# Decoder layer on eight cores: attention products in two halves, other orders in the last stage's queues, one early low part on VectorE

## The edit

The attention product of a tile, 12 matmuls in one call, becomes two calls of 6, and x1's transposes stand between the halves of tile 1. The calls of the last stage stand in another order on four engines. In the first stage the rope table comes in two loads, the low part of x tile 3 is written by VectorE in place of GpSimd, and a few of the first calls change places.

The short parts as a diff (`t` of a hunk is a tile):

```diff
@@ -166,7 +166,7 @@
 key_ps = psX[:, 0:DC * CP].rearrange("p (m n) -> p m n", m=DC)
...
 w_in = {n: sem(f"in_{n}") for n in
-        (*(f"{w}{c}" for w in ("wq", "wk") for c in range(DC)), "wv", "wo", "wa", "wp", "vp", "rhs", "rope",
+        (*(f"{w}{c}" for w in ("wq", "wk") for c in range(DC)), "wv", "wo", "wa", "wp", "vp", "rhs", "rope", "rope_rest",
          "pos", "mask", "id", "cT", "cn")}
@@ -301,11 +301,13 @@
     load_xT(2)
...
     load_x(2)
-    load(rope_s[:, :, :, :], rope, "rope")
+    load(rope_s[:, :, 0:2, :], rope[:, :, 0:2, :], "rope")
     for t in range(RING, T):
...
             load_x(t)
+        if t == RING:
+            load(rope_s[:, :, 2:T, :], rope[:, :, 2:T, :], "rope_rest")
         if t in (4, 5):
@@ -485,17 +487,18 @@
     first_scale(0)
...
     xT_lo(2)
-    first_scale(1)
-    xT_lo(3)
     for i in range(1, T + 1):
...
         if i == 1:
-            first_scale(2)
+            first_scale(1)
         if i > 1 and tile(i + 2):
...
         x_lo(i - 1)
+        if i == 1:
+            first_scale(2)
+            pool.wait_ge(s["xTl_set"], 3)
         if i > 1 and tile(i + 2):
@@ -643,9 +646,11 @@
     for i in range(1, T + 1):
...
             xT_hi(i + 2)
-        if tile(i):
+        if i > 1 and tile(i):
             first_norm(i)
         x_hi(i - 1)
+        if i == 1:
+            first_norm(1)
         if i == OWN - 1:
@@ -880,6 +885,8 @@
         dve.wait_ge(s["kc_set"], t + 1)
...
             dve.wait_ge(w_in["rope"], 16)
+        if t == 2:
+            dve.wait_ge(w_in["rope_rest"], 16)
         if t >= 2:
@@ -953,10 +960,14 @@
     dve.wait_ge(s["xTh_set"], 2)
...
     x_statistics(0)
-    x_statistics(1)
     first_bias(0)
...
     k_mul(0)
+    x_statistics(1)
+    dve.wait_ge(s["xTl_set"], 2)
+    dve.wait_ge(s["xTh_set"], 4)
+    dve.wait_ge(s["K_done"], 1)
+    split_lo(xTl[:, 0, :], xt[:, 0, :], xTh[:, 0, :], "xTl_set")
     x_statistics(2)
@@ -1417,15 +1428,21 @@
             last = pe.transpose(qT_bank(t)[:, c * P:(c + 1) * P], qn[:, t % 2, c * P:(c + 1) * P], id_s[:, :])
...

-    def attention_product(t):
+    def attention_half(t, n):

...
             pe.wait_ge(s["x1_set"], t - 1)
-        product(psO2[t % 2][:, :], chunk(qTh, t % RING), chunk(qTl, t % RING), rows(mh), rows(ml), DC,
-                "ml_set" if t == 0 else None).then_inc(s["P2_done"], 1)
+        q_h, q_l = chunk(qTh, t % RING), chunk(qTl, t % RING)
+        for c in (2 * n, 2 * n + 1):
+            if t == 0:
+                pe.wait_ge(s["ml_set"], c + 1)
+            last = product(psO2[t % 2][:, :], lambda _: q_h(c), lambda _: q_l(c), lambda _: mh[:, c, :],
+                           lambda _: ml[:, c, :], 1, None, c == 0, c == DC - 1)
+        if n == 1:
+            last.then_inc(s["P2_done"], 1)

@@ -1514,13 +1531,13 @@
         for _ in range(n):
...

+    k_sum()
     key_sums()
-    k_sum()
     last_y(0)
...
     last_y(2)
+    kv_part(0)
     last_y(3)
-    kv_part(0)
     kv_part(1)
```

More of the change, by code:

```diff
@@ L506, in _ @@
             head_products(1)
+            normalise_q(0)
             head_products(2)
-            normalise_q(0)
+            normalise_q(1)
             head_products(3)
-            normalise_q(1)
             normalise_q(2)
+            second_scale(0)
             normalise_q(3)
+            second_scale(1)
             residual_mean(0)
+            second_scale(2)
             residual_centred(0)
-            second_scale(0)
             residual_mean(1)
+            residual_mean(2)
+            second_scale(3)
+            residual_mean(3)
+            third_scale(0)
             residual_centred(1)
-            second_scale(1)
-            residual_mean(2)
             residual_centred(2)
-            second_scale(2)
-            residual_mean(3)
+            residual_whole(0)
+            residual_whole(1)
+            output_scale(0)
             residual_centred(3)
[L524 to L528, removed]
             third_scale(1)
+            third_scale(2)
+            output_scale(1)
             output(0)
-            output_scale(1)
-            residual_whole(2)
-            third_scale(2)
             output_scale(2)
             third_scale(3)
+            residual_whole(2)
             output(1)
@@ L794, in _ @@
             qT_hi(1)
+            x1T_out(0)
+            qT_hi(2)
             second_variance(0)
-            qT_hi(2)
+            second_variance(1)
+            hidden(0)
+            x1T_out(1)
+            half_tanh(0)
             score_scale(0)
-            x1T_out(0)
-            second_variance(1)
-            score_scale(1)
+            distances(0)
             qT_hi(3)
[L802 to L807, removed]
             gauss(0)
-            exponent(0)
             hidden(1)
             half_tanh(1)
+            exponent(0)
+            score_scale(1)
             distances(1)
-            attT_out(0)
             gauss(1)
             x1T_out(2)
+            second_variance(2)
+            attT_out(0)
+            exponent(1)
+            hidden(2)
+            score_scale(2)
+            x1T_out(3)
+            half_tanh(2)
             second_variance(3)
-            exponent(1)
-            x1T_out(3)
+            distances(2)
             third_variance(0)
-            hidden(2)
-            quantise(0)
[L822 to L827, removed]
+            attT_out(1)
+            hidden(3)
+            score_scale(3)
+            exponent(2)
+            half_tanh(3)
+            gauss(2)
+            quantise(0)
+            distances(3)
+            gauss(3)
+            attT_out(2)
             integers_out(0)
[L829 to L832, removed]
+            exponent(3)
             third_variance(1)
-            attT_out(2)
-            exponent(3)
             quantise(1)
@@ L1144, in _ @@
             centre_keys()
+            denominators(0)
             y_out_d(1)
-            denominators(0)
             y_out_d(2)
@@ L1150, in _ @@
             inverse_denominators(1)
+            kv_mask(0)
             denominators(2)
+            kv_mask(1)
+            kv_mask(2)
+            kv_mask(3)
             inverse_denominators(2)
[L1153 to L1156, removed]
             qT_lo(0)
-            kv_mask(3)
-            inverse_denominators(3)
             m_lo(0)
@@ L1164, in _ @@
             qT_lo(1)
+            denominators(3)
             first_sum(0)
+            inverse_denominators(3)
+            first_sum(1)
             second_mean(0)
             qT_lo(2)
-            first_sum(1)
             second_mean(1)
-            first_sum(2)
-            second_mean(2)
-            qT_lo(3)
             hidden_sum(0)
@@ L1175, in _ @@
             below_window(0)
+            first_sum(2)
+            qT_lo(3)
+            hidden_sum(1)
             best_score(0)
@@ L1178, in _ @@
             inverse_sum(0)
+            second_mean(2)
+            above_window(1)
+            below_window(1)
+            best_score(1)
             attention(0)
-            hidden_sum(1)
-            second_mean_negated(0)
[L1182 to L1187, removed]
-            second_sum(0)
[L1189 to L1197, removed]
+            exponent_bias(1)
+            first_sum(3)
+            inverse_sum(1)
+            second_mean(3)
+            hidden_sum(2)
+            attention(1)
+            second_mean_negated(0)
+            above_window(2)
+            second_sum(0)
             below_window(2)
             best_score(2)
+            exponent_bias(2)
+            row_maximum(0)
+            hidden_sum(3)
+            quant_scale(0)
+            second_mean_negated(1)
+            inverse_scale(0)
+            inverse_sum(2)
             above_window(3)
-            exponent_bias(2)
+            attention(2)
             below_window(3)
+            second_sum(1)
             best_score(3)
-            second_sum(1)
-            inverse_sum(2)
+            second_mean_negated(2)
             exponent_bias(3)
-            attention(2)
             row_maximum(1)
-            scaled(0)
             quant_scale(1)
             inverse_sum(3)
-            second_mean_negated(2)
             inverse_scale(1)
@@ L1215, in _ @@
             second_sum(2)
-            second_mean_negated(3)
             row_maximum(2)
+            scaled(0)
             quant_scale(2)
@@ L1221, in _ @@
             row_maximum(3)
+            quant_scale(3)
             scaled(1)
-            quant_scale(3)
             inverse_scale(3)
             scaled(2)
+            second_mean_negated(3)
             last_half(0)
@@ L1532, in _ @@
             qn_transposes(1)
-            attention_product(0)
-            attention_product(1)
+            attention_half(0, 0)
+            attention_half(0, 1)
+            attention_half(1, 0)
+            x1_transposes(0)
+            attention_half(1, 1)
             qn_transposes(2)
-            x1_transposes(0)
-            attention_product(2)
+            score_product(0)
```

(24 more changed lines are left out.)

## What the kernel has to compute

```python
def attn(x, Wq, Wk, Wv, Wo):                 # linear attention, 16 heads of 32
    q, k, v = split_heads(x @ Wq), split_heads(x @ Wk), split_heads(x @ Wv)
    q, k = relu(rope(q, cos, sin)), relu(rope(k, cos, sin))
    vk  = einsum('bhke,bhkd->bhed', pad(v, 1.0), k)
    num = einsum('bhed,bhld->bhle', vk, q)
    return merge(num[..., :-1] / (num[..., -1:] + 1e-6)) @ Wo

def xattn(ctx, c_t, W_a, W_p, V_p):          # local window of 4 context rows
    p_t = Sq * sigmoid(tanh(c_t @ W_p.T) @ V_p.T)
    window = clip(int(p_t) - 2 + arange(4), 0, Sq - 1)
    qw = ctx[window]
    a_t = softmax(einsum('btwq,cq,btc->btw', qw, W_a, c_t)) * exp(-(window - p_t)**2 / 2)
    return einsum('btw,btwq->btq', a_t, qw)

def ffn(lhs, rhs):                           # int8 rows times int8 columns
    q_lhs, q_rhs = round(lhs / lhs_scale), round(rhs / rhs_scale)
    return (q_lhs @ q_rhs) * lhs_scale * rhs_scale

x = x + attn(layernorm(x), Wq, Wk, Wv, Wo)   # x: (2, 2048, 512)
x = x + xattn(ctx_1024, layernorm(x), W_a, W_p, V_p)
x = x + ffn(layernorm(x), rhs)
```

## Where the time went without the edit

| | us |
|---|---|
| time, median of 3 runs | 166.56 (166.44 to 166.63) |
| the profiled execution, its own time | 166.4 |
| its span, core 3, the slowest of 8 (164.0 to 164.6) | 164.6 |
| TensorE busy in the span | 155.6 (94%) |
| VectorE busy | 124.9 (76%) |
| GpSimd busy | 111.1 (67%) |
| ScalarE busy | 88.3 (54%) |
| TensorE's share of the chain that ended last | 80% |

### Profiler output for the unedited kernel

One profiled execution on the slowest core, in us unless ns is written; L12 is line 12 of the kernel. 1 busy time (PEld: TensorE's weight loads), 2 busy tenths in 40 slices (PEclk: granted clock), 3 DMA queues, 4 the chain that ended last, 5 costly groups with the idle time before them and its releaser, 6 DMA issues.

```text
span 164.6 us, 2533 instructions; the slowest of 8 cores (164.0 to 164.6 us)
## 1 busy us (share of the span) xinstructions
PE 155.6 (94%) x738; PEld 121.5 (74%) x738; DVE 124.9 (76%) x242; ACT 88.3 (54%) x202; POOL 111.1 (67%) x141
## 2 busy tenths in 40 slices
PE   7999889999999999999999999999999979799990
PEld 7877578788888888888888889787876858683330
DVE  0469899999999999999999583552678235589953
ACT  3554666776556586536244945052325146498850
POOL 1016999999999999998739574091893333074980
PEclk9999999999999999999999999999999999999998
DMA  6999992079897988930001000600000000000113
GB/s 160 203 296 328 315 291 68 2 223 204 263 202 96 334 320 225 204 117 0 4 2 3 0 0 4 60 3 0 0 0 4 0 0 0 0 0 4 65 66 127
DMA packets 11335, 17.26 MB, mean 105 GB/s; under 512 B 2793, under 2 KB 3433, under 8 KB 11322
## 3 DMA queue, kind: packets, MB, share of 16 engines
q1 hardware_dynamic: 11322, 17.10, 38.3%
HBM read 16.05 MB, written 1.05 MB: 104 GB/s over the span
## 4 chain that ended last, share of the span: by engine, by line
PE 80%; DMA 5%; SPq 3%; POOL 3%; DVE 3%; ACT 2%; issue 2%; ACTq 0%; DVEq 0%; POOLq 0%
PE bank L1238 61%; DMA xt<-in_x_T 5%; PE bank L1452 3%; PE bank L1404 2%; PE bank L1393 2%; PE bank L1330 2%; PE bank L1471 2%; SPq L270 1%; PE bank L1494 1%; SPq L281 1%; PE bank L1417 1%; POOL R L407 1%; PE bank L1515 1%; POOL R L399 1%; ACT R L543 1%
## 5 line engine op out<-in xcount | busy, mean ns | idle before, releaser
L1238 PE MATMUL bank<-wkh,R 128*128 128x512 f32 x152 | 50.9, 398 | 1.2 <-DVE R L849 1.0
L1238 PE MATMUL bank<-R 128*128 128x512 f32 x192 | 47.4, 395 | 1.0 <-POOL R L407 1.0
L1238 PEld LDWEIGHTS bank<-R 128*128 128x128 f32 x192 | 35.8, 188 | 9.7 <-issue 1.9
L1238 PEld LDWEIGHTS bank<-wkh,R 128*128 128x128 f32 x152 | 28.5, 188 | 8.7 <-POOL R L399 1.3
L1238 PE MATMUL bank<-wkl,R 128*128 128x512 f32 x76 | 29.7, 391 | 0.0
L407 POOL TENSOR_TENSOR R<-xn,R 128x512 fp32r<-128x512 f32 x16 | 21.2, 1324 | 2.9 <-ACT R L543 2.9
L399 POOL TENSOR_TENSOR R<-xt,R 128x512 fp32r<-128x512 f32 x14 | 18.1, 1296 | 4.1 <-ACT R L543 4.0
L928 DVE SCALAR_TENSOR_TENSOR R<-kr,R 128x512 fp32r<-128x512 f32 x16 | 17.0, 1061 | 4.1 <-ACT R L587 4.1
L864 DVE SCALAR_TENSOR_TENSOR bank<-wsum,st,bank 128x512 f32<-128x512 f32 x20 | 14.9, 747 | 5.1 <-PE bank L1238 5.0
L376 POOL TENSOR_TENSOR st<-st,consts 128x1 f32<-128x1 f32 x24 | 17.2, 717 | 2.2 <-ACT st L563 1.4
L390 POOL TENSOR_TENSOR kr<-kT 128x256 f32<-128x256 f32 x16 | 13.0, 811 | 6.5 <-DVE kT L872 6.5
(11 more groups left out here) (153 smaller groups left out, 278.1 us busy)
## 6 DMA issues: line engine op xcount, KB each, us to landing
xt<-in_x_T SPq DMA_DIRECT2D x16, 256.0 KB, 5.8
x_own<-in_x SPq DMA_DIRECT2D x8, 256.0 KB, 6.5
xin<-in_x SPq DMA_DIRECT2D x8, 256.0 KB, 4.6
stage_k<-in_wk SPq DMA_DIRECT2D x4, 256.0 KB, 5.4
stage_q<-in_wq SPq DMA_DIRECT2D x4, 256.0 KB, 7.1
stage_k<-in_wa_T SPq DMA_DIRECT2D x4, 256.0 KB, 5.8
wv_s<-in_wv SPq DMA_DIRECT2D x4, 256.0 KB, 5.3
stage_q<-in_rhs_T SPq DMA_DIRECT2D x4, 256.0 KB, 8.2
```

The source lines that it names most:

```text
L1238: last = pe.matmul(ps, a(c), m(c), start=opens and c == 0 and k == 0, stop=closes and c == n - 1 and k == 2)
```

## Timing with the edit

The edit saved 1.6% of the run time.

| | before | after |
|---|---|---|
| time, median, us | 166.59 (166.44 to 167.21) | 164.07 (163.95 to 164.37) |
| the profiled execution's own time, us | 166.4 | 163.95 |
| its span on the slowest core, us | 164.6 (core 3) | 162.1 (core 7) |

The ratio is 0.9844, 95% interval 0.9816 to 0.9873: 2.5 us faster. The forecast was 164.6 us.

The account below looks back on a forecast made before the run. TensorE was taken to bound the middle, so time could come only from the two ends: 166.56 - 0.5 (start) - 1.5 (last stage), about 164.6 us, 8 in 10 between 163.2 and 166.0 us.

Parts of the forecast that it names:

- The middle keeps its length: From about 30 us to 131 us TensorE hardly stops and no product is taken away, so that stretch keeps its length.
- The first stage, 0.5 us of 1.24 us of waits: At the start, TensorE's waits for two low parts, 1.24 us together, shrink by 0.5 us.
- The last stage, 1.5 us of 1.93 us of waits: In the last stage, work that stood later fills TensorE's two waits, gaining 1.5 us of 1.93 us.
- The score chains: In the last stage, tile 0's chain starts some 5 us sooner, tile 3's only 1 to 2 us sooner.
- Some of VectorE's idle time behind it goes: Behind tile 3's tanh, VectorE was busy 11.68 of 14.00 us; some of the idle 2.3 us goes.
- the filler products: Behind tile 3's score chain in the last stage, these products cost TensorE nothing.
- The strongest way to the other side, blocked score chains: Tail: ScalarE's and GpSimd's queues block score chains, losing about 1 us, 167.4 us; slower by over 0.2% had 0.09.

## Afterwards

### Why the prediction was right, with one term too large and one too small

**The main cause.** TensorE's two waits in the last stage were filled: the one for the low part of query tile 2 and the one for the transposed attention of tile 0. From the first attention product to the end of the last score product the kernel took 22.31 us before and 19.94 us after, with the same calls: 2.37 of the 2.5 us measured (ratio 0.9844, 0.9816 to 0.9873). For the first wait this is shown by moving two calls back on TensorE alone (score product 0 and the transposes of x1 of tile 1, behind attention product 2): the wait returned with 1.41 us, a shorter one came behind it, the time went back to that of before (ratio 1.0015, 0.9986 to 1.0043), and this stretch to 22.41 us. The second wait stayed away in that run, and for its share there are only the rows: from the transposes to the context product 1.56 us before, 0.43 us after, with score product 2 now ahead of both. The two calls moved alone in the kernel before were not run.

- **The middle keeps its length.** The forecast said that the long stretch of TensorE could not shrink. It held: from the first sum product to the first attention product it is 104.48 us before and 104.43 us after on the slowest cores.
- **The first stage, 0.5 us of 1.24 us of waits: this step failed in its mechanism.** VectorE took over the low part of x tile 3, the wait of 0.27 us for it went (two of the eight cores had it), and GpSimd did rotate key 0 earlier, at 15.45 us in place of 17.05 us. But the first sum product needs two low parts, and the second one, the key's, came later: it stands in VectorE's queue behind the second key's rope products, and these start 1.99 us later (17.81 to 19.80 us), behind the subtraction, another tile's statistics and a wait of 0.59 us for a scale that GpSimd makes behind that rotation. The key's low part started at 20.46 us in place of 19.19 us, the wait of 0.97 us for GpSimd became one of 1.08 us for VectorE, and the product starts at 21.19 us in place of 21.16 us. The forecast had named that low part and still counted a gain. With the first stage put back alone the kernel took 164.61 us (ratio 0.9866, 0.9827 to 0.9904). Of the difference to the changed kernel 0.2 us lies ahead of the first attention product (median of the cores) and 0.4 us in the last store (2.66 against 2.25 us), which the forecast did not have and whose cause stays open. So 0.5 us is not refuted as a number, and if it is right it is so by luck. Moving the key's low part ahead did not release the time either: the wait came back at a later key product as 1.91 us, the clock fell behind it, and the kernel took 166.60 us (ratio 0.9986, 0.9959 to 1.0012).
- **The last stage, 1.5 us of 1.93 us of waits: mis-sized.** The mechanism was right, the term measured 2.37 us. All of the 1.93 us of idle time went. The other 0.44 us, all but 0.02 us, is in the way a wait was priced: from start to start the two waits cost 1.22 and 1.13 us, where the idle time shown was 0.97 and 0.96 us, since a matmul that need not wait starts ahead of the end of the one before, here by 0.25 and 0.17 us. Holding back a fifth of a wait that had enough work to fill it was caution without a row behind it.
- **The score chains.** Tile 0's score product came 4.90 us earlier (137.00 to 132.10 us), as forecast with some 5 us. Tile 3's tanh came 2.10 us earlier (147.99 to 145.89 us), at the upper edge of the 1 to 2 us given.
- **Some of VectorE's idle time behind it goes: wrong.** The stretch from the last score product to the last int8 product took 11.49 us before and 11.50 us after. The new lists there do not make the tail shorter; they keep it from growing. With those lists put back on all four engines it took 15.10 us on a core at full clock, and the kernel was slower than before (ratio 1.0120, 1.0062 to 1.0178). With one scale of GpSimd, a 128x1 power, put back behind a whole residual, the kernel took 170.57 us. Whether the filler products cost TensorE anything was not tried by itself.
- **The strongest way to the other side, blocked score chains.** The forecast gave 167.4 us for a loss of about 1 us; from 166.56 us that makes 167.6 us, or 167.1 us with the 0.5 us won at the start, so its figure fits neither sum. ScalarE did hold the first Gaussian behind query tile 3's high part, from 135.95 to 137.67 us, but TensorE came to that tile's attention only at 141.42 us, with 0.21 us of idle ahead of its weight load. The last normalisation on GpSimd ended at 135.51 us, a microsecond before its transposes at 136.54 us. The risk was real in kind, as the scale moved back shows, but not at those two calls.

The time came out 0.5 us under the forecast. The last stage gave 0.9 us more than its term, while the first stage's 0.5 us did not come by the waits it was counted on; that the sum is closer than its term for the last stage is partly luck.

The halves of attention product 1 are a small part: with them joined the stretch from the first attention product to the end of the last score product took 0.49 us more and the time was 164.66 us (ratio 0.9881, 0.9863 to 0.9899).

### What to carry to other kernels

When an engine waits for a hand-over that others need a microsecond and more to make, look for calls already released further down its queue and move them into that gap: here moving two calls back lost the whole 2.5 us. Price the gap from the start of the instruction ahead to the start of the one that waits, against the same pair where nothing waits: here 2.35 us, where the idle time shown was 1.93 us. Then follow what the earlier start does to the other queues, since a list tuned to the old arrivals can cost more than was won, above all where a small operation that many wait for stands behind a large one. A wait counts as gained only if every input of the waiting instruction comes earlier, so check also what the new order makes later.

### What the runs showed of the hardware

**A short wait can cost the clock.** With the key's low part moved ahead, TensorE waited 1.91 us at 25.15 us on core 4, with 0.4 us of other idle time since 13 us, and the granted clock of 24 to 30 us was 0.72, a mean between the two levels of 1.2 and 2.4 GHz; core 2 waited 1.64 us and kept 1.00. The 495 matmuls from the first sum product to the first attention product kept TensorE busy for 106.17 us on core 4 and 104.47 us on core 2: 1.7 us of clock. The 3.90 us wait of the kernel with one scale of GpSimd moved back was followed by 0.50, the lower level, from 152.79 to 158.00 us. The Trainium skill, "TensorE: Matmul & The Clock Gate", section "What's actually happening", says that a throttled clock is the default and that activity releases it. These rows agree in direction.

**VectorE is slowed beside GpSimd.** The last rows' output is made by VectorE from two SBUF tensors, in two halves of 256 columns, while GpSimd may be adding two SBUF tensors for another tile. The timeline of the kernel after:

```profile
157.44 1.26 POOL L485 TENSOR_TENSOR q_x<-q_x,qT 128x512 f32<-128x512 f32 x1
...
158.23 0.75 DVE L1150 SCALAR_TENSOR_TENSOR q_x<-qT,sm_,xc 128x256 f32<-128x256 f32 x1
```

The same operation of the kernel before:

```profile
159.32 1.26 POOL L483 TENSOR_TENSOR q_x<-q_x,qT 128x512 f32<-128x512 f32 x1 [0.38 <-DVE qT L1126]
...
160.60 0.48 DVE L1139 SCALAR_TENSOR_TENSOR q_x<-qT,sm_,xc 128x256 f32<-128x256 f32 x1
```

While GpSimd's add runs (to 158.70 us) the first half takes 0.75 us; begun 0.02 us behind that add, as before, it takes 0.48 us. This 0.27 us is at the end of the program: VectorE's last instruction starts 2.35 us behind the start of the last int8 product after, and 2.08 us before. The Trainium skill, "SBUF — State Buffer", section "SBUF: two separate sides", says that such an operation and one of GpSimd share a pair of ports as an exclusive lock. The direction agrees; a full block to 158.70 us and 0.48 us after it would have made 0.95 us, so by this measurement not all of the operation was held.
